# Q and K parts kept in SBUF, rows of maxima sent by transfer, layer norms in groups of four tiles

## The chip, the cores and the metric

One program runs on the eight cores of one Trainium2 chip, one quarter of a batch row's answer to each core, four cores to a batch row. The metric is the device time of the slowest core in microseconds.

## The reference, cut to what matters

Two layers, each an attention followed by (or within) a mixture of experts, on tokens of width 128, 16 heads of 8, 2 rows of 1,024 tokens. Cut to the parts that the kernel's stages compute:

```
x = x + 0.5 * experts0(layernorm(x))            # 8 experts of 512, top 2, capacity
a = layernorm(x)                                # causal attention with a decaying memory
q, k, v = split(a @ qkv_w + qkv_b)
scores = where(s > t, -inf, q @ k.T / sqrt(8))
seq = softmax(scores) @ v
x = x + (seq + gated * mem_val) @ out_w + out_b
x = x + 0.5 * experts0(layernorm(x))            # own batch row from here on
h = layernorm(x)                                # full attention inside a block of its own
u = layernorm(h) * g1 + b1
h = h + softmax(qf @ kf.T / sqrt(8)) @ vf @ Wo + bo
y = h + experts1(layernorm(h) * g2 + b2) ;  x = x + 0.5 * y   # 8 experts, top 1, and one for all
x = x + window_attention(layernorm(x))          # keys within 32 of the query
x = the block of "full" once more, for the core's own two query tiles of 128
```

(The factors are folded into the kernel's coefficients; the order of the stages is the kernel's.)

## The kernel before

The program is a plan of six parts: experts on all 16 tiles of 128 tokens, causal attention (two batch rows, 16 jobs), experts on the own 8 tiles, a block with full attention (8 jobs) and nine expert units, window attention (8 jobs), and the block again with a quarter of the queries (8 jobs). A job is a pair of heads.

**Exact products out of bf16.** Q and K of a stage are projected for all heads at once, a head to 8 partitions, and each is split into three bf16 parts (ScalarE writes the first, VectorE the other two, in `project`). A head's stack for scores has 6 groups of 8 rows: Q parts 0, 0, 1, 0, 2, 1 against K parts 0, 1, 0, 2, 0, 1; three further rows hold the negated row maxima of Q's side (also in three parts) against ones. A job's two heads lie at partitions 0 and 64 of `QS` and `KS` (three buffers), and the matmuls of the two heads take 64 rows each.

**Stacks.** SP stores the parts to DRAM in the stack's order (`q_stack_dram`, `k_stack_dram`, twelve stores to a batch row), waits for them, and loads a job with four transfers of 51 rows. The loads of the first three jobs follow the stores; that of job j + 3 waits until the last scores of job j are made.

**A job** goes through maxima (`max`: scores against all keys, in PSUM, reduced by VectorE), `split` (GpSimd splits the maxima into three parts), `rows` (TensorE transposes them, ScalarE copies three rows to each head's stack), `scores` (made again, transposed, now with the maxima subtracted), exponentials on ScalarE, `values` and `gather`. The order of these events is one list (`Mode.schedule`) that every engine follows for its own part; PSUM has a ring of three pairs of banks for `max`, `scores` and `rows`, so an event waits until the one three before it has left its bank. The lists differ: in the causal and full stages the rows of job j + 1 come before the last scores of job j, in the window stage after them (`scores j.1, max, rows j+1, max, scores j+1.0, values, max, max, scores j+1.1`).

**Exponentials** are kept in four buffers `PT`, three of which lie over `Qp`; ScalarE therefore waits for the stores before a stage.

**Layer norms** (`layer_norm`, VectorE) take the statistics of all tiles, one square root on ScalarE, one reciprocal, then normalize tile by tile; TensorE transposes four tiles as soon as they are there. The block of `full` and `quarter` does two in a row, since its input is itself normalized: LX and then XN.

## Time and profile before

| what | value |
|---|---|
| median of 3 runs | 1490.2 us (1478.25 to 1492.39) |
| profiled execution, its own time | 1492.57 us |
| its span, slowest core | 1490.7 us (cores 1481.9 to 1490.7) |
| granted clock, mean of the cores | 0.870 to 0.874 of full speed |
| busy share: TensorE, VectorE, ScalarE, GpSimd | 78%, 51%, 47%, 8% |
| DMA, mean over the span | 37 GB/s |

Busy shares are of one execution on the slowest core. A stage's limit can't be read from them; the chain of waits and the timeline tell what each stage waits for.

### The profile page before, as it was taken

Reading aid. Unit: us, or ns where it says so; the run is one execution under the profiler, and the core shown is the slowest. Engines: PE = TensorE matmul, PEld = TensorE weight load, DVE = VectorE, ACT = ScalarE, POOL = GpSimd, SP = SyncE. Lnnn points to the kernel's source line nnn. Section 1 sums busy time; section 2 is a strip of 40 time slices with the busy share of each in tenths; the row PEclk is TensorE's granted clock in tenths of the full one; section 3 lists DMA queues with packets and bytes.
Section 4 is the critical chain, followed back from the end, with each engine's and each line's share of the span. In section 5 each row is a group of like instructions: output and inputs, shape, how many; then the busy total and the mean of one; then the engine's idle time right before and its main releaser. Section 6 shows DMA issues by size and latency. Waiting matters only on the chain.

```text
span 1490.7 us, 26782 instructions; the slowest of 8 cores (1481.9 to 1490.7 us)
## 1 busy us (share of the span) xinstructions
PE 1168.6 (78%) x11319; PEld 798.9 (54%) x11319; DVE 757.2 (51%) x1580; ACT 694.4 (47%) x901; POOL 123.9 (8%) x285
## 2 busy tenths in 40 slices
PE   3899997807888888959996388888799946753767
PEld 3799997403444444557995022222599824441347
DVE  5222223678777777553224588784422244354543
ACT  2444443604666666724332077788444314422553
POOL 3000000382200000000000000000000001100100
PEclk9999999857999999968886589999799969856779
DMA  5000000320000000010100300010011031002013
GB/s 125 8 29 15 29 19 1 112 98 13 25 24 25 25 24 25 2 36 15 43 22 0 123 12 13 24 41 1 8 32 41 22 110 49 25 5 82 31 36 96
DMA packets 47722, 54.69 MB, mean 37 GB/s; under 512 B 4721, under 2 KB 28418, under 8 KB 47602
## 3 DMA queue, kind: packets, MB, share of 16 engines
q1 hardware_dynamic: 47602, 52.97, 11.2%
q8 instruction: 90, 1.47, 0.4%
q14 instruction: 30, 0.25, 0.1%
HBM read 37.38 MB, written 15.58 MB: 36 GB/s over the span
## 4 chain that ended last, share of the span: by engine, by line
PE 57%; DVE 20%; DMA 7%; ACT 6%; issue 5%; POOL 2%; SPq 2%; ACTq 0%; DVEq 0%
PE pO L943 17%; PE banks L930 13%; DVE negmax L1756 11%; PE pO L1125 6%; DMA KS<-k_stack_dram 5%; PE banks L1090 3%; PE banks L1068 3%; PE pO L846 2%; PE pO L1139 2%; ACT QS L1437 2%; ACT Qp L1425 2%; PE banks L1190 1%; PE banks L1052 1%; DVE W L1773 1%; PE banks L989 1%
## 5 line engine op out<-in xcount | busy, mean ns | idle before, releaser
L1756 DVE TENSOR_REDUCE negmax<-banks 128x2 f32<-128x1024 f32 (+4 forms) x384 | 398.8, 1065 | 192.5 <-PE banks L1068 102.4
L1346 ACT ACTIVATE hidden<-banks,bias 128x512 f32<-128x512 f32 (+1 forms) x300 | 191.5, 662 | 263.9 <-PE banks L930 260.5
L1425 ACT ACTIVATE Qp<-banks 128x1024 f32<-128x1024 f32 x240 | 244.7, 1025 | 123.7 <-PE banks L1052 81.0
L943 PEld LDWEIGHTS pO<-W,hidden 128*128 128x128 f32 x2256 | 274.9, 200 | 5.5 <-issue 0.6
L943 PE MATMUL pO<-W,hidden 128*128 128x128 f32 x2256 | 275.9, 283 | 0.4 <-issue 0.4
L1637 DVE SCALAR_TENSOR_TENSOR X<-pO,coef,X 128x128 f32<-128x128 f32 x282 | 79.8, 344 | 344.0 <-PE pO L943 344.0
L1068 PE MATMUL banks<-KS,QS 64*128 64x512 bf16 x704 | 136.4, 395 | 126.8 <-DVE negmax L1756 52.4
L930 PE MATMUL banks<-XS,W1S 128*128 128x512 f32 (+1 forms) x900 | 223.8, 400 | 11.2 <-DVE W1S L1665 8.6
L930 PEld LDWEIGHTS banks<-XS,W1S 128*128 128x128 f32 x900 | 166.8, 200 | 41.3 <-issue 7.0
L1068 PEld LDWEIGHTS banks<-KS,QS 64*128 64x128 bf16 x704 | 34.7, 95 | 235.8 <-issue 104.5
L1125 PE MATMUL pO<-Qp,VJ 128*32 128x256 f32 (+1 forms) x2208 | 159.2, 371 | 0.6 <-ACT Qp L1425 0.6
L1090 PE MATMUL banks<-QS,KS 64*128 64x512 bf16 (+3 forms) x768 | 123.7, 354 | 27.0 <-DVE negmax L1756 16.2
L1437 ACT ACTIVATE QS<-banks 3x1024 bf16<-3x1024 bf16 (+1 forms) x80 | 71.0, 887 | 132.7 <-PE banks L1190 131.7
L1425 ACT ACTIVATE PT<-banks 128x1024 f32<-128x1024 f32 x80 | 82.0, 1025 | 54.5 <-PE banks L1052 35.8
L1052 PE MATMUL banks<-halves 64*128 64x64 bf16 (+3 forms) x1216 | 94.4, 237 | 0.0
L1125 PEld LDWEIGHTS pO<-Qp,VJ 128*32 128x32 f32 x2208 | 52.6, 114 | 46.9 <-issue 19.6
L846 PE MATMUL pO<-const,XN 128*128 128x128 f32 x84 | 22.1, 433 | 68.8 <-DVE XN L1539 52.7
L1090 PEld LDWEIGHTS banks<-QS,KS 64*128 64x128 bf16 x768 | 34.0, 96 | 77.0 <-DVE negmax L1756 34.1
L1052 PEld LDWEIGHTS banks<-halves 64*128 64x128 bf16 x1216 | 58.7, 99 | 20.5 <-issue 2.5
L846 PEld LDWEIGHTS pO<-const,XN 128*128 128x128 f32 x84 | 14.9, 216 | 74.4 <-DVE XN L1539 41.6
L1125 PE MATMUL pO<-PT,VJ 128*32 128x256 f32 (+1 forms) x736 | 50.4, 352 | 0.4 <-ACT PT L1425 0.3
L800 POOL CAST negparts<-negmax 128x16 bf16<-128x16 f32 (+1 forms) x40 | 9.7, 242 | 346.0 <-DVE negmax L1760 346.0
(232 smaller groups left out, 973.6 us busy)
## 6 DMA issues: line engine op xcount, KB each, us to landing
W<-in_L_ffn_W_dram SPq DMA_DIRECT2D x64, 256.0 KB, 3.1
KS<-k_stack_dram SPq DMA_DIRECT2D x80, 108.4 KB
k_stack_dram<-Kp SPq DMA_DIRECT2D x30, 272.0 KB, 4.0
QS<-q_stack_dram SPq DMA_DIRECT2D x64, 102.0 KB
q_stack_dram<-Qp SPq DMA_DIRECT2D x24, 256.0 KB, 3.7
X<-in_L_attn_x_dram SPq DMA_DIRECT2D x4, 256.0 KB, 4.9
W<-in_L_ffn_rW_dram SPq DMA_DIRECT2D x4, 256.0 KB, 3.1
hidden<-in_mask_consts_dram SPq DMA_DIRECT2D x4, 128.0 KB
```

The lines of the kernel that those rows point to most:

```text
L846: ins = pe.transpose(bank[:, q * P:(q + 1) * P], a, ident)
L930: ins = pe.matmul(pU[c][:, 0:w], W1S[k][wp][:, c * P:(c + 1) * P], XS[xp][:, blk, 0:w], start=(m == 0), stop=(m == 2))
L943: ins = pe.matmul(y[:, r * P:(r + 1) * P], hidden[u % 2][:, c, r * P:(r + 1) * P], W2[k][:, c, :], start=(c == 0), stop=(c == FC - 1))
L1052: ins = pe.matmul(o[m], selected(hh, m), mask, start=False, stop=(m == 1), skip_group_check=True)
L1068: ins = pe.matmul(o[:, 0:w], Q[:, t * P:(t + 1) * P], K[:, WIN + at:WIN + at + w], start=True, stop=not last, skip_group_check=True)
L1090: ins = pe.matmul(o[:, x:x + count * P], K[:, WIN + kt * P:WIN + (kt + 1) * P], Q[:, q * P:(q + count) * P], start=(x == 0), stop=not caus ...
L1125: ins = pe.matmul(o, w, tiles, start=(c == 0 and m == 0), stop=(c == mode.H - 1), skip_group_check=True)
L1346: act.activation(hidden[u % 2][:, c, 0:w], pU[c][:, 0:w], ACT.Gelu, bias=bias1[k][:, c:c + 1]).then_inc(gelu_done, 1)
L1425: act.activation(PT[at % PT_RING], pair.rearrange("p h f -> p (h f)"), ACT.Exp, scale=SCALE).then_inc(exp_done, 1)
L1437: ins = act.activation(QS[j % BUFFERS][at:at + PARTS, 0:mode.QW], rows[at:at + PARTS, 0:mode.QW], ACT.Copy)
L1637: ins = dve.scalar_tensor_tensor(X[:, t, :], pO[u % 2][:, r * P:(r + 1) * P], coef[:, e, t:t + 1], X[:, t, :], ALU.mult, ALU.add)
L1756: dve.tensor_reduce(dst, src, AX_X, ALU.max, negate=True).then_inc(a_free, 1)
```

## The change

Qp and Kp become one tensor each for the three parts, and nothing lies over them any more (PT has a second buffer of its own and two halves of XN). A load copies straight from the parts: for each head and for Q and for K three transfers, of 24, 16 and 8 rows, out of the head's 8 partitions; a group of rows is a head's 8 dims with up to three parts to each, and on K's side one part is read up to three times. So a job has twelve transfers instead of four. The DRAM stacks, the stores, the waits for them and the constant rows (`fix_rows`) fall away. SP loads Q for two jobs when Q's parts are ready, K for the two when K's are, then the third job, and from there follows the schedule: at `rows` it waits for the rows and sends them, after a job's last scores it loads the job three later.

The parts of the maxima are packed for one transpose; ScalarE copies its result (48 rows of 128, or 12) to `max_rows`, and SP sends 24 (or 6) rows to three partitions of each head's stack. TensorE's bank is free after ScalarE's copy; the job's first scores wait for the transfers. The matmuls of `max` read 48 rows and those of `scores` 51 instead of 64.

`layer_norm` works in groups of four tiles: statistics of the next group, then normalization of the one before, each with its own square root and reciprocal. The doubled norm becomes one pass with 1/sqrt((1 + eps) var + eps^2), and LX is made by GpSimd in `add_out_bias`. The first memory buffer `phiW` moves to another place.

The diff, cut to its core:

```diff
+Q_GROUPS = [(0, 3), (0, 2), (0, 1)]
+K_GROUPS = [(0, 1), (1, 1), (2, 1)]
+GROUP_ROWS = [(0, 3), (3 * DH, 2), (5 * DH, 1)]
...
-        Qp = [sb(f"Qp_{k}", [P, BATCH, SEQ], BF16) for k in range(PARTS)]
-        Kp = [sb(f"Kp_{k}", [P, BATCH, PADDED], BF16) for k in range(PARTS)]
+        Qp = sb("Qp", [P, PARTS, BATCH, SEQ], BF16)
+        Kp = sb("Kp", [P, PARTS, BATCH, PADDED], BF16)
...
-        PT = [Qp[k][:, :, :].rearrange("p b t -> p (b t)").bitcast(F32) for k in range(PARTS)] + [PT_own[:, :]]
+        PT_more = sb("PT_more", [P, SEQ])
+        XN_all = XN[:, :, :].rearrange("p t c -> p (t c)")
+        PT = [PT_own[:, :], PT_more[:, :], XN_all[:, 0:SEQ], XN_all[:, SEQ:2 * SEQ]]
...
-        negparts = sb("negparts", [P, TB, P], BF16)
+        negparts = sb("negparts", [P, 2 * PARTS * TB], BF16)
+        max_rows = [sb(f"max_rows_{k}", [2 * PARTS * TB, P], BF16) for k in range(2)]
...
-            def fix_rows():
-                sp.wait_ge(set_up, 3)
-                n3 = HEADS * PARTS
-                for b in range(BATCH):
-                    sp.dma_start(q_dram[b, :, MAXROW:MAXROW + PARTS, :], KS[1][0:n3, 0:SEQ]).then_inc(fixed_rows, 16)
-                    sp.dma_start(k_dram[b, :, MAXROW:MAXROW + PARTS, :], KS[0][0:n3, :]).then_inc(fixed_rows, 16)
-                sp.wait_ge(fixed_rows, 64)
-                sp.wait_ge(set_up, 4)
             def stacks(mode):
+                def load(j, which):
+                    k, b = j % BUFFERS, 2 * j // HEADS
+                    parts, groups, dst, w = (Kp, K_GROUPS, KS, PADDED) if which else (Qp, Q_GROUPS, QS, mode.QW)
+                    src = 1 if mode.kind == "quarter" and not which else b
+                    for hh in range(2):
+                        at = (2 * j + hh) % HEADS * DH
+                        for (part, count), (row, copies) in zip(groups, GROUP_ROWS):
+                            into = dst[k][STACK * hh + row:STACK * hh + row + copies * DH, 0:w]
+                            held = parts[at:at + DH, part:part + count, src, 0:w]
+                            if count < copies:
+                                held = held.broadcast_to([DH, copies, w])
+                            sp.dma_start(into, held).then_inc(stack_in[k], 16)
+                            n.loads[k] += 1
                 if not n.parts:
-                    fix_rows()
-                def load(j):
-                    k = j % BUFFERS
-                    for hh in range(2):
-                        for dst, src, w in ((QS, q_heads, mode.QW), (KS, k_heads, PADDED)):
-                            sp.dma_start(dst[k][STACK * hh:STACK * hh + LOAD_ROWS, 0:w], src[2 * j + hh, :, 0:w])\
-                              .then_inc(stack_in[k], 16)
-                    n.loads[k] += 4
-                for b in range(mode.batches):
-                    for which, (parts, part_of, dst) in enumerate(((Qp, Q_PART, q_dram), (Kp, K_PART, k_dram))):
-                        n.parts += 1
-                        sp.wait_ge(parts_ready, n.parts)
-                        src, w = (b, PADDED) if which else (1 if mode.kind == "quarter" else b, mode.QW)
-                        for grp in range(6):
-                            rows = HEAD_ROWS[grp]
-                            sp.dma_start(dst[b, :, rows.start:rows.stop, 0:w], parts[part_of[grp]][:, src, 0:w])\
-                              .then_inc(stack_stored, 16)
-                    n.stored += 16 * 12
-                    sp.wait_ge(stack_stored, n.stored)
-                    if b == 0:
-                        for j in range(BUFFERS):
-                            load(j)
-                for j in range(BUFFERS, mode.jobs):
-                    sp.wait_ge(st_ready, n.g + mode.H * (j - BUFFERS + 1))
-                    load(j)
+                    sp.wait_ge(set_up, 3)
+                for which in range(2):
+                    sp.wait_ge(parts_ready, n.parts + which + 1)
+                    for j in range(2):
+                        load(j, which)
+                for which in range(2):
+                    load(2, which)
+                for what, j, x in mode.schedule():
+                    if what == "rows":
+                        n.rows[j % 2] += 2
+                        sp.wait_ge(rows_ready, n.a + j + 1)
+                        rows = PARTS * mode.TQ
+                        for hh in range(2):
+                            at = STACK * hh + ROWS
+                            sp.dma_start(QS[j % BUFFERS][at:at + PARTS, 0:mode.QW].rearrange("m (t q) -> m t q", q=P),
+                                         max_rows[j % 2][rows * hh:rows * (hh + 1), :]).then_inc(rows_in[j % 2], 16)
+                    elif what == "scores" and x == mode.H - 1 and j + BUFFERS < mode.jobs:
+                        sp.wait_ge(st_ready, n.g + mode.H * (j + 1))
+                        sp.wait_ge(parts_ready, n.parts + 2 * (2 * (j + BUFFERS) // HEADS) + 2)
+                        for which in range(2):
+                            load(j + BUFFERS, which)
+                n.parts += 2 * mode.batches
                 n.g += mode.H * mode.jobs
+                n.a += mode.jobs
                 for k in range(BUFFERS):
                     sp.wait_ge(stack_in[k], 16 * n.loads[k])
+                for k in range(2):
+                    sp.wait_ge(rows_in[k], 16 * n.rows[k])
...
+                if mode.kind in ("full", "quarter"):
+                    for t in mode.out_tiles:
+                        ins = pool.tensor_scalar(LX[:, t, :], X[:, t, :], mv[:, t, 0:1], rstd[:, t, 0:1], ALU.subtract, ALU.mult)
+                    link(ins)
...
+                        by_head = negparts[:, 0:2 * PARTS * tq].rearrange("p (h m t) -> p h m t", h=2, m=PARTS)
+                        parts = [by_head[:, :, m, :] for m in range(PARTS)]
...
+            def stacked(k, rows, pair):
+                return [(QS[k][STACK * hh:STACK * hh + rows], KS[k][STACK * hh:STACK * hh + rows], pair[:, hh]) for hh in range(2)]
...
-                heads = [(QS[k][STACK * hh:STACK * (hh + 1)], KS[k][STACK * hh:STACK * (hh + 1)], pair[:, hh]) for hh in range(2)]
+                heads = stacked(k, ROWS, pair)
...
+                heads = stacked(k, ROWS + PARTS, pair)
...
-                            pe.wait_ge(rows_ready, n.rows + j + 1)
+                            n.rows[j % 2] += 2
+                            pe.wait_ge(rows_in[j % 2], 16 * n.rows[j % 2])
...
-                        rows = pair[:, 0].bitcast(BF16)
-                        for t in range(mode.TQ):
-                            ins = pe.transpose(rows[:, t * P:(t + 1) * P], negparts[:, t, :], identb)
-                        ins.then_inc(rows_out, 1)
-                        emptied[m] = rows_ready, n.rows + j + 1
+                        rows = 2 * PARTS * mode.TQ
+                        pe.transpose(pair[0:rows, 0].bitcast(BF16)[:, 0:P], negparts[:, 0:rows], identb).then_inc(rows_out, 1)
...
+            def norm_turn(tiles, gb=None, twice=False):
+                for quad in quads(tiles):
+                    n.var += 1
+                    act.wait_ge(var_ready, n.var)
+                    held = tiles_of(spread, quad)[:, :, 0:1 + twice]
+                    act.activation(held, held, ACT.Sqrt).then_inc(std_ready, 1)
...
-                act.wait_ge(stack_stored, n.stored)
...
-                        rows = pair[:, 0].bitcast(BF16)
-                        act.wait_ge(rows_out, n.rows + j + 1)
-                        for hh in range(2):
-                            at = STACK * hh + MAXROW
-                            ins = act.activation(QS[j % BUFFERS][at:at + PARTS, 0:mode.QW], rows[at:at + PARTS, 0:mode.QW], ACT.Copy)
-                        ins.then_inc(rows_ready, 1)
+                        rows = 2 * PARTS * mode.TQ
+                        act.wait_ge(rows_out, n.splits + j + 1)
+                        act.activation(max_rows[j % 2][0:rows, :], pair[0:rows, 0].bitcast(BF16)[:, 0:P], ACT.Copy).then_inc(rows_ready, 1)
...
-            def layer_norm(src, dst, tiles, signal=True):
-                for t in tiles:
-                    if t % 4 == 0 and n.u == 0:
-                        dve.wait_ge(x_loaded[t // 4], 16)
-                    ins = dve.bn_stats(stats[:, t, :], src[:, t, :])
-                link(ins)
-                for t in tiles:
-                    ins = dve.bn_aggr(mv[:, t, :], stats[:, t, :])
-                link(ins)
-                var = tiles_of(mv, tiles)[:, :, 1]
-                dve.tensor_scalar(var, var, EPS, None, ALU.add).then_inc(var_ready, 1)
-                n.std += 1
-                dve.wait_ge(std_ready, n.std)
-                link(dve.reciprocal(tiles_of(rstd, tiles), tiles_of(std, tiles)))
-                for quad in quads(tiles):
+            def layer_norm(src, dst, tiles, twice=False):
+                def spreads(quad):
                     for t in quad:
-                        ins = dve.tensor_scalar(dst[:, t, :], src[:, t, :], mv[:, t, 0:1], rstd[:, t:t + 1],
+                        if n.u == 0 and t == quad[0]:
+                            dve.wait_ge(x_loaded[t // 4], 16)
+                        ins = dve.bn_stats(stats[:, t, :], src[:, t, :])
+                    link(ins)
+                    for t in quad:
+                        ins = dve.bn_aggr(mv[:, t, :], stats[:, t, :])
+                    link(ins)
+                    var, held = tiles_of(mv, quad)[:, :, 1], tiles_of(spread, quad)
+                    if twice:
+                        dve.tensor_scalar(held[:, :, 1], var, 1.0 + EPS, EPS * EPS, ALU.mult, ALU.add)
+                    dve.tensor_scalar(held[:, :, 0], var, EPS, None, ALU.add).then_inc(var_ready, 1)
+                def normed(quad):
+                    n.std += 1
+                    dve.wait_ge(std_ready, n.std)
+                    link(dve.reciprocal(tiles_of(rstd, quad)[:, :, 0:1 + twice], tiles_of(spread, quad)[:, :, 0:1 + twice]))
+                    for t in quad:
+                        ins = dve.tensor_scalar(dst[:, t, :], src[:, t, :], mv[:, t, 0:1], rstd[:, t, twice:twice + 1],
                                                 ALU.subtract, ALU.mult)
-                    if signal:
-                        ins.then_inc(xn_ready, 1)
-                if not signal:
-                    link(ins)
+                    ins.then_inc(xn_ready, 1)
+                for m, quad in enumerate(quads(tiles)):
+                    spreads(quad)
+                    if m:
+                        normed(quads(tiles)[m - 1])
+                normed(quads(tiles)[-1])
...
-                    layer_norm(X, LX, arg.normed, False)
-                    layer_norm(LX, XN, arg.normed)
+                    layer_norm(X, XN, arg.normed, True)
```

## Rows read from the trace of the kernel before

**Rows 1.** The page's chain of work that ended last, shares by line.

```profile
PE pO L943 17%; PE banks L930 13%; DVE negmax L1756 11%; PE pO L1125 6%; DMA KS<-k_stack_dram 5%; PE banks L1090 3%; PE banks L1068 3%; PE pO L846 2%; PE pO L1139 2%; ACT QS L1437 2%; ACT Qp L1425 2%; PE banks L1190 1%; PE banks L1052 1%; DVE W L1773 1%; PE banks L989 1%
```

**Rows 2.** Timeline, full stage's start: start us, us, engine, [idle <-releaser].

```profile
819.27 3.81 SPq L664 DMA_DIRECT2D q_stack_dram<-Qp  x6
...
823.40 4.96 SPq L664 DMA_DIRECT2D k_stack_dram<-Kp  x6
...
839.85 1.47 PE L1068 MATMUL banks<-KS,QS 64*128 64x512 bf16 x6 [18.32 <-DMA KS<-k_stack_dram]
```

**Rows 3.** Timeline, start of the window stage.

```profile
1204.62 3.76 SPq L664 DMA_DIRECT2D q_stack_dram<-Qp  x6
...
1208.74 4.75 SPq L664 DMA_DIRECT2D k_stack_dram<-Kp  x6
...
1234.53 0.41 PE L1083 MATMUL banks<-QS,KS 64*128 64x64 bf16 x16 [1.52 <-ACT QS L1437]
```

**Rows 4.** Timeline, first maxima of the quarter stage.

```profile
1358.19 1.46 PE L1068 MATMUL banks<-KS,QS 64*128 64x512 bf16 x6 [15.67 <-DMA KS<-k_stack_dram]
```

**Rows 5.** Timeline, jobs of the window stage, SP and TensorE.

```profile
1237.74 0.23 SPq L652 DMA_DIRECT2D QS<-q_stack_dram  x1
...
1238.70 0.30 SPq L652 DMA_DIRECT2D KS<-k_stack_dram  x1
...
1245.66 0.50 PE L1062 MATMUL banks<-KS,QS 64*128 64x192 bf16 x4 [2.48 <-DMA KS<-k_stack_dram]
...
1277.26 0.23 SPq L652 DMA_DIRECT2D QS<-q_stack_dram  x1
...
1282.11 0.41 PE L1083 MATMUL banks<-QS,KS 64*128 64x64 bf16 x16 [1.54 <-ACT QS L1437]
...
1285.92 0.60 PE L1052 MATMUL banks<-halves 64*128 64x512 bf16 x4
```

**Rows 6.** Stretches: us, busy by engine, then PEclk, DMA share, GB/s.

```profile
205.50:207.50 2.00, 2.00 (x17) 1.91 (x16) 0.00 (x0) 1.35 (x2) 0.00 (x0) 1.00 0.68 192
...
821.00:830.00 9.00, 0.53 (x4) 0.32 (x3) 2.21 (x4) 0.69 (x2) 1.20 (x2) 0.66 0.98 332
...
1239.50:1244.50 5.00, 2.15 (x62) 1.12 (x60) 2.09 (x3) 2.62 (x3) 0.04 (x1) 1.00 0.20 77
...
1374.50:1377.50 3.00, 0.66 (x18) 0.38 (x16) 0.93 (x2) 1.19 (x2) 0.82 (x4) 1.00 0.20 75
```

**Rows 7.** Timeline, rows of maxima in a causal job.

```profile
456.86 2.04 ACT L1437 ACTIVATE QS<-banks 3x1024 bf16<-3x1024 bf16 x2 [0.66 <-PE banks L1190]
...
458.96 0.23 PE L1068 MATMUL banks<-KS,QS 64*128 64x128 bf16 x2 [0.94 <-ACT QS L1437]
...
460.10 0.39 PE L1090 MATMUL banks<-QS,KS 64*128 64x512 bf16 x2 [0.61 <-ACT Qp L1425]
```

**Rows 8.** Timeline, rows of maxima in a full job.

```profile
931.53 2.04 ACT L1437 ACTIVATE QS<-banks 3x1024 bf16<-3x1024 bf16 x2
...
933.63 0.39 PE L1068 MATMUL banks<-KS,QS 64*128 64x512 bf16 x2 [1.03 <-ACT QS L1437]
```

**Rows 9.** A small copy (timeline); DMA issues: KB each, us to landing.

```profile
268.77 0.28 ACT L1404 ACTIVATE V<-pO 128x128 f32<-128x128 f32 x1 [0.86 <-PE pO L1025]
...
out_dram<-X SPq DMA_DIRECT2D x1, 128.0 KB, 1.8
...
W<-in_L_ffn_W_dram SPq DMA_DIRECT2D x64, 256.0 KB, 3.1
```

**Rows 10.** Timeline, layer norms: the program's first, then the full stage's.

```profile
10.71 3.26 DVE L1532 TENSOR_SCALAR mv<-mv 128x16 f32<-128x16 f32 x1
...
799.83 1.65 DVE L1526 BATCH_NORM_STATS2 stats<-X 128x6 f32<-128x128 f32 x8
...
802.63 0.20 DVE L1536 RECIPROCAL rstd<-std 128x8 f32<-128x8 f32 x1 [0.28 <-ACT std L1299]
...
808.09 2.14 DVE L1539 TENSOR_SCALAR XN<-LX,mv,rstd 128x128 f32<-128x128 f32 x8
```

66 lines of the change are left out of this document (20 added, 46 removed).

## The prediction

> **What bounds the kernel now.** I read the chain of waits first. Its costliest lines belong to the expert layers (L943, L930), which the change leaves alone; then come the row maxima on the vector engine (L1756), the value products (L1125) and, at 5%, loads of a K stack [rows 1]. So the change can reach the starts of attention stages, the loads, the rows of maxima and the layer norms: a few per cent in all, made of small terms that each have to be placed in a stage.
>
> The timeline places the loads. In the full stage the last Q part is ready when SP begins to store Q at 819.27 us, the last K part at 823.40, and the first maxima start at 839.85 after 18.32 us of an idle TensorE [rows 2]. The window stage repeats this: Q 1204.62, K 1208.74, first scores 1234.53 [rows 3]; so does the quarter stage, with 15.67 us idle [rows 4]. In the causal stage the first maxima wait for the vector engine's work on the memory lines, and nothing is to be had there.
>
> Inside the window stage a job is so short that each load is waited for. The load behind job 0 is issued from 1237.74, the last of its four transfers at 1238.70, and the maxima that need it start at 1245.66 after a wait of 2.48 us [rows 5]. Five such loads begin between 1237.74 and 1277.26 [rows 5]. In the causal and full stages jobs are long and loads early enough; there the stall at the rows of maxima counts: ScalarE copies twice for 2.04 us and TensorE waits 0.94 us (causal) or 1.03 us (full) for the bank [rows 7, 8].
>
> **The pace of the new loads** decides most, and no row shows a copy from SBUF to SBUF. A window load was 2 x (51 x 2,048 + 51 x 2,176) = 431 KB (421 KiB); it becomes 2 x 48 x (2,048 + 2,176) = 406 KB, in twelve transfers of 24, 16 and 8 rows instead of four. While loads ran, the DMA engines were 0.20 busy and moved 77 GB/s, that is three of sixteen engines at 24 GB/s each [rows 6]; the stores that read 128 partitions moved 332 GB/s with all busy [rows 6]. So one end is 406 KB at 332 GB/s, 1.2 us. For the other end: each new transfer reads only eight partitions, and the one row that reads few, 48 partitions of a K stack at 205.5 us, moved 192 GB/s at 0.68 busy, 17.6 GB/s an engine against 20.8 for the stores [rows 6]. Taken per partition that is 4 GB/s, 32 GB/s for eight, 12.7 us a load. I take 7.2 us (56 GB/s), near the middle of the two (6.95) and near the 7.9 us that a load takes now. Below 3.8 us nothing more is gained: four issues take 1.26 us on SP (1237.74 to 1238.70 + 0.30 [rows 5]), twelve 3.8.
>
> Two rules of the Trainium skill bear on this. By the first the sum would be that of the rival "fast copies", by the second that of my forecast.
>
> **The change part by part.**
>
> Layer norms. The full stage's two passes over eight tiles run from 799.83 to 808.09 + 2.14 = 810.23, 10.4 us, 5.2 a pass [rows 10]. Each further group adds an epsilon addition and a reciprocal (0.20) with gaps, about 0.45. One pass in two groups with two more small additions: 6.0, so -4.4. The quarter's ten tiles, scaled: 2 x 6.5 becomes 6.5 + 0.9 + 0.6, -4.9. The expert and causal norms over sixteen tiles have three further groups, and what follows waits for all of them: +1.35 each, for two. The window's norm and the second norm of the full stage: +0.9 together. The first norm of the program is worse: there the epsilon addition took 3.26 us instead of 0.2, from 10.71 to about 14 [rows 10], while GpSimd's string of memsets ran. In groups, the second group's addition comes earlier and meets the same string; two groups' statistics and all sixteen normalizations then follow its end, which is about 1 us sooner (one memset is gone), instead of the sixteen alone: +2.4, between 0 and +4. Sum -3.3. The residual copy that moves to GpSimd (eight small operations) lies beside the projections, where GpSimd idles until V is there; if it were late, the stage would be later by some 3 us.
>
> Starts. The store and the wait for it fall away. Full: loads of Q for two jobs begin at 819.27; with 2.4 us of issue and landing (7.9 us for a load now, of which 431 KB at 77 GB/s are 5.6) and data of 7.0 for Q and 3.7 for the first K, the first maxima start at 832.4 instead of 839.85: -7.5. For the quarter, with a quarter of Q's columns, -8, estimated by the same pattern.
>
> Rows of maxima, causal and full. One transpose and one copy of 128 columns (0.28, as for V [rows 9]) replace eight and two: the bank is free 1.76 us earlier, and the stall of about 1 us goes. What is late next is the transfer: copied at 456.86 + 0.28, two issues on SP (0.30), and landing 1.8 us (the output's store) to 3.1 us (a weight) after issue [rows 9]: 459.3 to 460.6, against 460.10 when the next job's scores start now [rows 7]. I take 1.8, since these are 6 KB each: -0.8 us in 15 jobs, -12; at 3.1 it is +0.5 each. Full: the 1.03 us of seven jobs, -7; behind it the vector engine's reductions are next. On SP the rows of a job come ahead of the load in these stages, and the wait for them holds up nothing that is due.
>
> Window. Here the order on SP is the load first, then the next job's rows, in one queue. The scores of the next job therefore wait for the rows, which wait for a load that nobody needs yet. With S the issue of a load: rows land at S + 2.4 + 7.2 = S + 9.6 if they can't overtake its data, and at S + 5.9 if they can (3.8 of issues, 0.3, 1.8). From the first score part to the end of the second are 4.4 us (1282.11 to 1285.92 + 0.60) [rows 5]. A job becomes 14.0 us, five of them 70; now those five take 1286.5 - 1237.74 = 48.8: +21.2. The start: three loads' data are through at 1204.62 + 2.4 + 21.6 = 1228.6 and with them the first rows, against 1234.53 [rows 3]: -5.9. Sum +15.3. The last jobs have no load ahead and cost as before (2.04 + 0.5 against 0.28 + 0.35 + 1.8).
>
> Quarter. Rows precede the loads. A load of 258 KB at 56 GB/s takes 4.6 us; now 274 KB at 75 GB/s take 3.6 [rows 6]: +1.0 for five, and +1.6 at the last rows, which lie on the chain. With the start: -1.4.
>
> Weights of the following experts now wait on SP behind the last rows, most of a job ahead of their use: nothing.
>
> Sum: -3.3 - 7.5 - 12 - 7 + 15.3 - 1.4 = -15.9 on the profiled execution's 1492.6 us, 1476.7. That execution lies 2.4 above the median of the three; I forecast 1474.
>
> **The rivals.**
>
> Fast copies: a load's data take under 4 us. Full start -12.5, window start -13 and five jobs of 10.3 (+2.7), quarter -8, the rest as above: -53, and 1437 by the median. For it: sixteen engines together, not three, moved 332 GB/s. Against: the row with few source partitions is the slow one [rows 6].
>
> Slow copies, the slower side: if the eight source partitions set the pace, each microsecond of load time costs 5 us in the window's five jobs, 3 at its start and some 6 in the quarter and the full start, about 14. From 8.3 us a load (49 GB/s) the gains are eaten; at 10 us 1513, at 12.7 us 1551. For it: the per-partition figure above; against: three engines alone already moved 77 GB/s.
>
> Late rows: the small transfers land 3.1 us after issue or later, so that a wait on a transfer takes the place of ScalarE's copies. The -12 and -7 are gone, and 2 more come at the ends: 1474 + 12 + 7 + 2 = 1495. For it: a bank wait becomes a wait through SP, queue and landing; against: the output's 1.8.
>
> **How the numbers follow.** Forecast 0.42 (own range 1461 to 1488), fast copies 0.25, slow copies 0.14, late rows 0.14, 0.05 for what I don't see (score matmuls on 48 rows that no longer run two at a time, for one). A change below 1% of 1490, 15 us, is about what a measurement can't tell from none: between 1475 and 1505. The forecast lies on that edge: half of it, and all of the fast copies, 0.47 to 0.48 faster; the other half, most of the late rows and a little of the slow copies 0.35 same; 0.17 slower. A range of 1434 to 1508 leaves out the slower part of the slow copies, some of the unseen and the tail of the fast ones, about 0.2.
>
> **What would show it.** DMA busy share and GB/s during loads: 0.5 busy at about 56 GB/s for the forecast, near 190 for fast copies. Window: scores waiting for a transfer into QS behind twelve load issues, jobs near 14 us. Causal and full: ScalarE's copy near 0.3 us, next scores within 3 us of it. First maxima about 8 us sooner in full and quarter. The program's first transposes ending about 2 us later. The prediction is wrong if the rows overtake the load, or if the starts don't move because another engine is late.

## The result and the profile of the changed kernel

The changed kernel took 1547.84 us in the median of four runs (1544.92 to 1595.48) against 1484.22 of four runs of the kernel before on the same chip: a ratio of 1.042 (95% interval 1.033 to 1.051), slower. The forecast was 1474, the range ended at 1508. Times with disturbed runs among them are compared by their ratio, which leaves those out.

Stage lengths say where the time went. A stage runs here from the first statistics of its norm to those of the next norm, on the slowest core of the profiled execution:

| stage | before, us | changed, us | difference | predicted |
|---|---|---|---|---|
| experts on all tiles | 253.8 | 258.7 | +4.9 | +2.4 |
| causal attention | 398.7 | 394.9 | -3.8 | -10.65 |
| experts on own tiles | 147.3 | 131.6 | -15.7 | +1.35 |
| full attention | 258.7 | 243.5 | -15.2 | -18.9 |
| nine expert units | 132.1 | 132.2 | 0 | +0.45 |
| window attention | 130.5 | 178.4 | +47.9 | +15.75 |
| quarter attention | 116.9 | 150.5 | +33.6 | -6.3 |
| last units | 52.8 | 53.9 | +1.1 | 0 |

(The predicted column is the prediction's terms sorted into these stages: full is norms -4.4, start -7.5, rows -7; quarter is -4.9 and -1.4; the +0.9 of the window's norm and the full stage's second norm are split evenly.) Window and quarter lose 81.5 us, the rest gains 28.7, and of that 15.7 belong to no edit, as the last section shows.

The page's chain of work that ended last, by engine and by line:

```profile
PE 55%; DVE 20%; SPq 12%; DMA 6%; ACT 4%; issue 3%; POOL 2%; DVEq 0%; ACTq 0%
PE pO L932 16%; PE banks L919 12%; DVE negmax L1746 10%; SPq L632 9%; PE pO L1118 6%; DMA QS<-max_rows 4%; PE banks L1083 3%; PE banks L1061 3%; PE pO L1132 2%; SPq L652 2%; PE banks L1041 2%; DVE XN L1526 1%; PE pO L835 1%; DVE W L1763 1%; PE banks L978 1%
```

(SPq is the time in which SP issues transfers.) Before, loads of a K stack stood at 5% [rows 1]. Now SP's queue itself stands at 12%, 9% of it in the line that issues the loads (L632): the time is not in data on the way but in the engine that sends them off.

The timeline of one job of the window stage, SP and TensorE, which answers to [rows 5]:

```profile
1243.82 4.39 SPq L632 DMA_DIRECT2D QS<-Qp  x6
...
1248.26 4.28 SPq L632 DMA_DIRECT2D KS<-Kp  x6
...
1252.58 1.55 SPq L652 DMA_DIRECT2D QS<-max_rows  x2
...
1255.35 0.61 PE L1076 MATMUL banks<-QS,KS 51*128 51x64 bf16 x16 [9.62 <-DMA QS<-max_rows]
...
1263.00 4.39 SPq L632 DMA_DIRECT2D QS<-Qp  x6
```

A load holds SP for 4.39 + 4.28 = 8.7 us without a gap, its rows for another 1.55, the scores start 1.2 us after that, TensorE has then waited 9.62 us, and 7.65 us of work later the next load begins: 19.2 us a job, where a job before took some 10. In the quarter stage the rows go first, and the maxima wait for the load instead:

```profile
1401.27 1.54 SPq L652 DMA_DIRECT2D QS<-max_rows  x2
...
1402.91 4.39 SPq L632 DMA_DIRECT2D QS<-Qp  x6
...
1407.35 4.28 SPq L632 DMA_DIRECT2D KS<-Kp  x6
...
1413.44 0.60 PE L1061 MATMUL banks<-KS,QS 48*128 48x512 bf16 x2 [5.99 <-DMA KS<-Kp]
...
1417.12 1.54 SPq L652 DMA_DIRECT2D QS<-max_rows  x2
```

One job is 1417.12 - 1401.27 = 15.85 us, 10.2 of them issues. Q's six transfers carry a quarter of the columns here and still take 4.39 us, as in the window stage: an issue takes 0.71 to 0.73 us whatever it moves.

The starts of the full and the window stage, which answer to [rows 2, 3]:

```profile
801.03 9.04 SPq L632 DMA_DIRECT2D QS<-Qp  x12
810.11 8.60 SPq L632 DMA_DIRECT2D KS<-Kp  x12
...
816.32 1.46 PE L1061 MATMUL banks<-KS,QS 48*128 48x512 bf16 x6 [14.84 <-DMA KS<-Kp]
...
1189.99 0.50 PE L1055 MATMUL banks<-KS,QS 48*128 48x192 bf16 x4 [7.84 <-DMA KS<-Kp]
```

In the full stage the first maxima come 816.32 - 801.03 = 15.3 us after Q's parts are ready; before it was 839.85 - 819.27 = 20.6 [rows 2]. K's issues stand behind nine microseconds of Q's.

Stretches with loads of the causal, the full and the window stage (us; then busy time by engine, PEclk, DMA share, GB/s), against [rows 6]:

```profile
426.35:427.05 0.70, 0.70 (x10) 0.25 (x12) 0.70 (x4) 0.40 (x2) 0.00 (x0) 1.00 0.39 56
...
862.00:871.00 9.00, 8.24 (x80) 2.86 (x78) 7.11 (x8) 6.51 (x7) 0.29 (x1) 1.00 0.28 42
1244.00:1253.00 9.00, 1.73 (x45) 0.86 (x33) 1.82 (x3) 1.48 (x3) 0.22 (x1) 0.86 0.28 41
```

While one transfer's data run they move 56 GB/s; over a whole load it is 41 or 42, because they pause until the next issue.

### The profile page after: what moved, and what is told of

Read it like the earlier page. It is cut to its first block, busy times and chain, and to the rows that moved or that the text cites. A ratio compares the mean times of both kernels' runs of the same rounds, so it can differ in the third digit from the quotient of the medians.

```text
span 1543.7 us, 26632 instructions; the slowest of 8 cores (1537.3 to 1543.7 us)
## 1 busy us (share of the span) xinstructions
PE 1182.3 (77%) x11087; PEld 790.9 (51%) x11087; DVE 751.1 (49%) x1555; ACT 637.0 (41%) x873; POOL 124.7 (8%) x293
## 4 chain that ended last, share of the span: by engine, by line
PE 55%; DVE 20%; SPq 12%; DMA 6%; ACT 4%; issue 3%; POOL 2%; DVEq 0%; ACTq 0%
PE pO L932 16%; PE banks L919 12%; DVE negmax L1746 10%; SPq L632 9%; PE pO L1118 6%; DMA QS<-max_rows 4%; PE banks L1083 3%; PE banks L1061 3%; PE pO L1132 2%; SPq L652 2%; PE banks L1041 2%; DVE XN L1526 1%; PE pO L835 1%; DVE W L1763 1%; PE banks L978 1%
## 5 line engine op out<-in xcount | busy, mean ns | idle before, releaser
L932 PEld LDWEIGHTS pO<-W,hidden 128*128 128x128 f32 x2256 | 263.1, 192 | 4.8
L932 PE MATMUL pO<-W,hidden 128*128 128x128 f32 x2256 | 263.9, 275 | 0.0
L1410 ACT ACTIVATE XN<-banks 128x1024 f32<-128x1024 f32 x160 | 163.6, 1026 | 176.3 <-PE banks L1041 111.5
L1061 PE MATMUL banks<-KS,QS 48*128 48x512 bf16 x704 | 139.5, 401 | 117.4 <-DMA KS<-Kp 60.0
L1083 PE MATMUL banks<-QS,KS 51*128 51x512 bf16 (+3 forms) x768 | 128.3, 368 | 49.4 <-DMA QS<-max_rows 34.6
L1061 PEld LDWEIGHTS banks<-KS,QS 48*128 48x128 bf16 x704 | 34.8, 95 | 226.9 <-issue 109.4
L1118 PE MATMUL pO<-XN,VJ 128*32 128x256 f32 (+1 forms) x1472 | 108.6, 380 | 0.3 <-ACT XN L1410 0.3
L1410 ACT ACTIVATE PT_more<-banks 128x1024 f32<-128x1024 f32 x80 | 82.0, 1026 | 60.6 <-PE banks L1041 43.9
L1083 PEld LDWEIGHTS banks<-QS,KS 51*128 51x128 bf16 x768 | 33.5, 97 | 112.6 <-DMA QS<-max_rows 46.8
L1041 PEld LDWEIGHTS banks<-halves 64*128 64x128 bf16 x1216 | 61.0, 103 | 20.4 <-issue 3.0
L1118 PE MATMUL pO<-PT_more,VJ 128*32 128x256 f32 (+1 forms) x736 | 55.6, 387 | 0.0
```

Of the source, the lines that this page charges most:

```text
L932: ins = pe.matmul(y[:, r * P:(r + 1) * P], hidden[u % 2][:, c, r * P:(r + 1) * P], W2[k][:, c, :], start=(c == 0), stop=(c == FC - 1))
L1041: ins = pe.matmul(o[m], selected(hh, m), mask, start=False, stop=(m == 1), skip_group_check=True)
L1061: ins = pe.matmul(o[:, 0:w], Q[:, t * P:(t + 1) * P], K[:, WIN + at:WIN + at + w], start=True, stop=not last, skip_group_check=True)
L1083: ins = pe.matmul(o[:, x:x + count * P], K[:, WIN + kt * P:WIN + (kt + 1) * P], Q[:, q * P:(q + count) * P], start=(x == 0), stop=not caus ...
L1118: ins = pe.matmul(o, w, tiles, start=(c == 0 and m == 0), stop=(c == mode.H - 1), skip_group_check=True)
L1410: act.activation(PT[at % PT_RING], pair.rearrange("p h f -> p (h f)"), ACT.Exp, scale=SCALE).then_inc(exp_done, 1)
```

## Experiments

Theory 1 was that the issue of an SBUF to SBUF transfer, 0.65 to 0.77 us of the issuing queue whatever its size, is the loss. Theory 2 was the prediction's own slow rival: the pace of data out of eight partitions. Theory 3 was the place of the rows behind the load in SP's queue. Stage lengths of all runs, as above, and the first maxima after the norm's first statistics:

| kernel | ratio (95%) | causal | full | window | quarter | first maxima: full, window, quarter |
|---|---|---|---|---|---|---|
| before | 1 | 398.7 | 258.7 | 130.5 | 116.9 | 40.0, 34.5, 37.1 |
| changed | 1.042 (1.033 to 1.051) | 394.9 | 243.5 | 178.4 | 150.5 | 31.1, 29.1, 27.8 |
| half_data | 1.040 (1.037 to 1.043) | 395.6 | 239.8 | 176.4 | 146.5 | 30.6, 28.6, 27.2 |
| rows_first | 1.038 (1.033 to 1.042) | 395.1 | 241.9 | 170.6 | 150.6 | 31.1, 29.1, 27.8 |
| rows_by_act | 1.049 (1.043 to 1.056) | 439.0 | 244.2 | 147.6 | 136.9 | 30.6, 28.9, 27.3 |
| k_by_act | 1.070 (1.065 to 1.074) | 455.9 | 277.3 | 158.6 | 116.6 | 26.4, 24.8, 23.4 |
| norms_alone | 1.000 (0.996 to 1.004) | 399.0 | 255.1 | 129.8 | 109.3 | 36.5, 34.9, 30.8 |
| loads_from_dram | 0.987 (0.985 to 0.990) | 394.8 | 240.8 | 137.2 | 109.7 | 32.6, 30.4, 28.2 |
| three_copied | 0.989 (0.985 to 0.993) | 392.5 | 234.8 | 140.4 | 113.1 | 26.4, 25.0, 23.7 |
| twelve_from_dram | 1.028 (1.023 to 1.033) | 397.9 | 245.5 | 165.9 | 130.5 | 35.3, 34.0, 31.4 |
| rows_52 | 0.978 (0.975 to 0.981) | 398.6 | 254.1 | 123.3 | 96.8 | 35.5, 30.3, 33.7 |
| mixed | 0.960 (0.957 to 0.964) | 391.8 | 236.7 | 122.0 | 91.2 | 26.4, 31.5, 28.4 |

For norms_alone the lengths are those of core 0, for twelve_from_dram of core 5.

### Half of the data

```diff
                     parts, groups, dst, w = (Kp, K_GROUPS, KS, PADDED) if which else (Qp, Q_GROUPS, QS, mode.QW)
+                    w = w // 2
```

> Changed kernel, but each of the twelve transfers of a load moves only the left half of its columns (the right halves of the stacks keep what lay there, so the scores are others); number and order of transfers are the same. Theory 1, the issue: an SBUF to SBUF transfer holds SP for 0.65 to 0.77 us whatever its size, 8.7 us a load, and that sets the time: 1548 us as the changed kernel, within 8. Theory 2, the data's pace from eight source partitions, as the rival 'slow copies' had it: a load's data take half as long, which at the prediction's 14 us per microsecond of load should give 40 us or more back: 1510 or less.

Measured: 1554.49 us, a ratio of 1.040, no different from the changed kernel's. SP's queue in the window stage, and a stretch of 18 us with a load in it:

```profile
1260.60 4.39 SPq L633 DMA_DIRECT2D QS<-Qp  x6
1265.04 4.28 SPq L633 DMA_DIRECT2D KS<-Kp  x6
...
1250.00:1268.00 18.00, 9.88 (x169) 6.44 (x169) 4.19 (x7) 2.82 (x4) 1.22 (x5) 0.59 0.07 11
```

Half the bytes, the same 4.39 and 4.28 us of issue, the same time. Theory 2 is out.

### Rows ahead of the load in the window stage

```diff
+                    for ev in events:
+                        if ev[0] == "scores" and ev[2] == mode.H - 1:
+                            held_back.append(ev)
+                        elif ev[0] == "rows":
+                            ordered += [ev] + held_back
+                            held_back = []
+                    events = ordered + held_back
-                for what, j, x in mode.schedule():
+                for what, j, x in events:
```

> Changed kernel, but in the window stage SP sends the next job's rows of maxima ahead of the load that it has to issue anyway. If the rows' place in SP's queue is the main cost of the window stage (theory 3), its five jobs of 19.2 us come down to 10 us each: 45 us off, about 1503. By theory 1 the load's 8.7 us of issue then stand between the rows and the maxima of the job three later instead: jobs of about 14.6 us (1.55 rows, 8.7 issue, 1.8 landing, 2.5 work), some 23 us off, about 1525, and the quarter stage stays as it is. Theory 2 expects the same as theory 1 here.

Measured: 1551.64 us, 1.038; the window stage fell by 7.8 us, not by 23 or 45. Its SP and TensorE:

```profile
1247.91 4.39 SPq L632 DMA_DIRECT2D QS<-Qp  x6
...
1252.35 4.28 SPq L632 DMA_DIRECT2D KS<-Kp  x6
1258.47 0.13 PEld L1066 LDWEIGHTS banks<-KS,QS 48*128 48x128 bf16 x4 [4.73 <-DMA KS<-Kp]
...
1263.32 1.55 SPq L663 DMA_DIRECT2D QS<-max_rows  x2
1264.97 4.39 SPq L632 DMA_DIRECT2D QS<-Qp  x6
```

The wait has moved from the rows to the maxima: a job is 1264.97 - 1247.91 = 17.1 us. From the maxima to the next rows lie 4.9 us, where I had put 2.5. Theory 3 is out as the main cost; the order is worth 2 us a job while the load takes SP 8.7.

### ScalarE sends the rows

```diff
-                        sp.wait_ge(rows_ready, n.a + j + 1)
...
                         act.activation(max_rows[j % 2][0:rows, :], pair[0:rows, 0].bitcast(BF16)[:, 0:P], ACT.Copy).then_inc(rows_ready, 1)
+                        act.wait_ge(rows_ready, n.splits + j + 1)
+                        half = PARTS * mode.TQ
+                        for hh in range(2):
+                            at = STACK * hh + ROWS
+                            act.dma_start(QS[j % BUFFERS][at:at + PARTS, 0:mode.QW].rearrange("m (t q) -> m t q", q=P),
+                                          max_rows[j % 2][half * hh:half * (hh + 1), :]).then_inc(rows_in[j % 2], 16)
```

> Changed kernel, but ScalarE itself sends the rows of maxima on its own queue, behind its copy; SP issues loads alone. Theory 1: window jobs fall from 19.2 to about 11.7 us (8.7 issue, 1.8 landing, 1.2 work; five jobs, -37), quarter jobs from 15.8 to 13 (-14), and ScalarE's 1.5 us of issue costs up to 1 us in each of 22 causal and full jobs: 1500 to 1515. Theory 3 (place in the queue): the same 45 us off in the window, nothing in the quarter: 1503 plus what ScalarE loses. If ScalarE's issues are not hidden in causal and full at all, those stages become slower by about 1.5 us a job.

Measured: 1563.9 us, 1.049, worse than the changed kernel. Window -30.8 and quarter -13.6 against it are near what theory 1 gave (-37 and -14), but the causal stage became 44.1 us longer, 2.9 a job on average over 15 jobs, for 1.5 us of issue. ScalarE in a causal job:

```profile
452.49 0.27 ACT L1413 ACTIVATE max_rows<-banks 48x128 bf16<-48x128 bf16 x1 [0.26 <-PE banks L1176]
452.79 1.50 ACTq L1418 DMA_DIRECT2D QS<-max_rows  x2
...
454.38 1.02 ACT L1403 ACTIVATE PT<-banks 128x1024 f32<-128x1024 f32 x1 [1.63 <-PE pO L1111]
```

Its next exponential starts 0.1 us after the issues end. The 2.9 us are an average over unlike jobs. Two of them, each from one copy of rows to the next (us; busy time by engine, PEclk, DMA share, GB/s):

```profile
582.70:600.90 18.20, 15.88 (x224) 8.34 (x223) 13.74 (x22) 9.97 (x12) 1.12 (x5) 1.00 0.17 24
600.90:623.50 22.60, 20.22 (x223) 10.44 (x221) 13.77 (x22) 10.07 (x11) 1.12 (x5) 0.77 0.15 20
```

At a granted clock of 1.00 a job takes 18.2 us, 0.6 more than in the changed kernel (17.6). With as many matmuls at a mean clock of 0.77, because TensorE was granted half speed for part of it, a job takes 22.6. So the issues themselves are worth some 9 us of the 44 (an estimate, 0.6 in 15 jobs), and most of the rest goes with the lower clock, 0.79 over the stage against 0.87. What lets it fall in one job and not in the next isn't shown. In the full stage, where it hardly fell, the same issues cost about 0.5 us a job (23.4 us against 22.9).

### ScalarE issues K's half of the loads

```diff
-                        for which in range(2):
-                            load(j + BUFFERS, which)
+                        load(sp, mode, j + BUFFERS, 0)
...
                         act.activation(PT[at % PT_RING], pair.rearrange("p h f -> p (h f)"), ACT.Exp, scale=SCALE).then_inc(exp_done, 1)
+                        if x == H - 1 and j + BUFFERS < mode.jobs:
+                            act.wait_ge(parts_ready, n.parts + 2 * (2 * (j + BUFFERS) // HEADS) + 2)
+                            load(act, mode, j + BUFFERS, 1)
```

> Changed kernel, but the K half of each load (six of the twelve transfers) is issued by ScalarE on its own queue, behind the last exponential of the job that frees the buffer; Q stays on SP. Bytes and partitions are the same. Theory 1: a load takes SP 4.4 us and ScalarE 4.3 beside it: window jobs about 14.5 (-23), quarter jobs about 11.5 (-22), starts some 4 us earlier each: 1490 to 1505. Theory 2: the data take as long as before, so nothing is gained: 1540 to 1555.

Measured: 1598.6 us, 1.070. Window -19.8, quarter -33.9 (116.6, the length before), first maxima 4.3 to 4.7 us sooner in all three stages: theory 1's local terms (-23, -22, -4), and theory 2, which expected nothing, is out again. Causal became 61 us longer, full 34. A causal job of ScalarE:

```profile
412.04 4.87 ACTq L594 DMA_DIRECT2D KS<-Kp  x6
...
417.01 1.02 ACT L1411 ACTIVATE XN<-banks 128x1024 f32<-128x1024 f32 x1 [3.95 <-PE banks L1079]
```

4.87 us of issues stand in front of an exponential, and 4.1 us a job (61 / 15) come out on average. The clock has a part in this too: causal jobs took 19.8 to 20.8 us at 0.91 to 0.92 and 23.7 to 24.0 at 0.71 to 0.72.

### The norms alone

```diff
...
-                    layer_norm(X, LX, arg.normed, False)
-                    layer_norm(LX, XN, arg.normed)
+                    layer_norm(X, XN, arg.normed, True)
```

> Kernel before with the layer norm part of the change alone: groups of four tiles, one pass for the doubled norm, LX by GpSimd. The prediction's term was -3.3 us in all: full stage -4.4, quarter -4.9, expert and causal norms +1.35 each, the program's first norm +2.4. The changed kernel's trace has the first stage 4.9 us longer, so I expect that term nearer +5: total between -4 and 0 us, a ratio of 0.997 to 1.000. A rival: the groups let TensorE start earlier in every stage, and the gain is 10 us or more (0.993).

Measured: ratio 0.9998 (0.9955 to 1.004), no difference, as expected. By stages it is a sum of both signs: the first stage 258.9 us against 254.2 on the same core before, full's first maxima 36.5 us after the norm's start against 39.6, quarter's 30.8 against 37.0.

### Loads from DRAM, all else changed

```diff
+                        sp.dma_start(dst[b, :, grp * DH:(grp + 1) * DH, 0:w], parts[:, part_of[grp], src, 0:w])\
+                          .then_inc(stack_stored, 16)
...
-                            sp.dma_start(into, held).then_inc(stack_in[k], 16)
...
+                            sp.dma_start(dst[k][STACK * hh:STACK * hh + ROWS, 0:w], src[2 * j + hh, :, 0:w])\
+                              .then_inc(stack_in[k], 16)
```

> Changed kernel with the stacks stored to DRAM and loaded from there again (stacks of 48 rows, four transfers a job): rows of maxima by transfer, norms in groups, PT beside Qp stay. Theory 1 (the issue of SBUF to SBUF transfers is the whole loss): window and quarter fall back by some 80 us to about their length of before; what stays is the causal and full stages' gain (together some 15 us by the changed kernel's rows at equal starts) less about 1 us a job in window and quarter, where two issues and the landing replace ScalarE's copies: 1475 to 1490, a ratio of 0.985 to 0.997. Rival, late rows: the transfer of the rows costs as much as it gives, 0.997 to 1.005. If the ratio is still above 1.01, something other than the loads' issue is at work.

Measured: 1476.35 us, ratio 0.987 (0.985 to 0.990), within the range of theory 1. The loads alone make the step from 1.042 to 0.987; the rival of late rows is out. SP's queue in the window stage:

```profile
1218.28 0.33 SPq L638 DMA_DIRECT2D QS<-q_stack_dram  x1
...
1219.57 0.42 SPq L638 DMA_DIRECT2D KS<-k_stack_dram  x1
1220.04 1.48 SPq L659 DMA_DIRECT2D QS<-max_rows  x2
```

A load holds SP for 1.7 us. And the first maxima come 32.6, 30.4 and 28.2 us after the norm, within 1.6 us of the changed kernel's: the detour over DRAM costs hardly more than 24 issues.

### Twelve transfers, but from DRAM

```diff
+                            for row, copies in GROUP_ROWS:
+                                sp.dma_start(dst[k][STACK * hh + row:STACK * hh + row + copies * DH, 0:w],
+                                             src[2 * j + hh, row:row + copies * DH, 0:w]).then_inc(stack_in[k], 16)
...
```

> As the run with loads from DRAM, but each load in twelve transfers of 24, 16 and 8 rows, as in the changed kernel; only the source differs from it: DRAM instead of the parts in SBUF. The prediction put twelve issues at 3.8 us, by loads from DRAM. Theory 1a, the source in SBUF makes an issue long: here an issue takes 0.25 to 0.42 us, a load 3 to 5 us of SP, and ten loads on the path cost some 2.5 us each over the run with four transfers: a ratio of 1.00 to 1.01. Theory 1b, any transfer of so few rows holds SP for 0.65 us or more: window and quarter as in the changed kernel, a ratio of 1.03 to 1.045.

Measured: 1531.66 us, 1.028, between both expectations. The cores differ here. The first and the last three issues of a load on core 5, then on core 4:

```profile
1228.98 1.24 SPq L639 DMA_DIRECT2D QS<-q_stack_dram  x3
...
1233.04 1.34 SPq L639 DMA_DIRECT2D KS<-k_stack_dram  x3
```

```profile
1238.71 1.04 SPq L639 DMA_DIRECT2D QS<-q_stack_dram  x3
...
1242.39 1.04 SPq L639 DMA_DIRECT2D KS<-k_stack_dram  x3
```

An issue takes 0.42 us in the median on cores 1, 3, 5 and 7 and 0.31 on the others, within what 1a had, and 1b is out; a load takes SP 5.4 us from end to end on core 5 and 4.3 to 4.7 on core 4. What I had too low is the price of a microsecond on this path. Window and quarter follow the load's time on SP: 1.7 us gives 137.2 and 109.7, 4.3 to 4.7 (core 4) gives 157.6 and 123.2, 5.4 (core 5) gives 165.9 and 130.5, 8.7 gives 178.4 and 150.5. So the count of transfers and the source in SBUF both matter in both stages, in shares that depend on the core: in the window the count makes 28.7 us and the source 12.5 on core 5, but 20.4 and 20.8 on core 4; in the quarter 20.8 and 20.0, but 13.5 and 27.3. Why a source in SBUF makes an issue longer, and why an issue is longer on the odd cores, isn't shown.

### Three jobs copied, the others from DRAM

```diff
+                        for j in range(COPIED):
+                            copy(sp, mode, j, 0)
...
+                for b in range(mode.batches):
+                    for which in range(2):
+                        sp.wait_ge(parts_ready, n.parts + 2 * b + which + 1)
+                        store(b, which)
...
+                for j in range(COPIED):
+                    copy(act, mode, j, 1)
```

> As the run with loads from DRAM, but the first three jobs of each attention stage are copied SBUF to SBUF, Q's transfers issued by SP and K's by ScalarE, and the stores for the later jobs follow on SP. With K on ScalarE the first maxima came 26.4, 24.8 and 23.4 us after the norm's start in full, window and quarter, against 40.0, 34.5 and 37.1 in the kernel before, of which the norms are some 10: so about 26 us less than with loads from DRAM, 1450 to 1465, a ratio of 0.970 to 0.980. Rival: the stores end so late (three jobs' Q issues 13 us, stores 9, landing 4) that the fourth job's load is waited for, and the window gives back about 10 us.

Measured: 1478.57 us, 0.989, no gain over loads from DRAM. The starts came as expected (26.4, 25.0, 23.7), and full is 6 us shorter, but window and quarter give it back. The start of the window stage:

```profile
1195.72 7.42 SPq L644 DMA_DIRECT2D q_stack_dram<-Qp  x6
...
1203.18 6.52 SPq L644 DMA_DIRECT2D k_stack_dram<-Kp  x6
1203.18 0.27 ACT L1451 ACTIVATE max_rows<-banks 48x128 bf16<-48x128 bf16 x1 [20.48 <-issue]
1209.75 1.60 SPq L675 DMA_DIRECT2D QS<-max_rows  x2
1212.65 0.45 PEld L1098 LDWEIGHTS banks<-QS,KS 51*128 51x128 bf16 x16 [13.09 <-DMA QS<-max_rows]
```

It is not the fourth load that waits, as my rival had it: the first job's rows are ready at 1203.45 and stand behind the stores until 1209.75. What the copies won, SP's queue took.

### One row more

```diff
-LOAD_ROWS = ROWS + PARTS
+LOAD_ROWS = ROWS + PARTS + 1
...
+                    sp.dma_start(q_dram[b, :, LOAD_ROWS - 1, :], KS[1][0:HEADS, 0:SEQ]).then_inc(fixed_rows, 16)
+                    sp.dma_start(k_dram[b, :, LOAD_ROWS - 1, :], KS[1][0:HEADS, :]).then_inc(fixed_rows, 16)
```

> Kernel before with one row of zeros more in each head's stack, so that a load takes 52 rows instead of 51; nothing else changes. With 48 rows the loads from DRAM ran wide (first maxima of the full stage 32.6 us after the norm's start, of which the norms explain 4 of the 7.4 us gained); with 51 they kept three engines busy (share 0.20). If the row count is the reason, the loads of 52 rows run at a share of 0.5 or more, starts come 3 us sooner in three stages and the five loads that the window waits for (2.5 us each) lose most of that: -15 to -20 us, a ratio of 0.985 to 0.990. If the loads' pace has another reason, or the stores set the start, no change: 0.997 to 1.003.

Measured: 1463.54 us, ratio 0.978 (0.975 to 0.981), more than expected. A stretch with a load in the window stage:

```profile
1239.00:1242.00 3.00, 2.11 (x46) 1.14 (x35) 2.21 (x3) 2.48 (x4) 0.84 (x4) 1.00 0.46 147
```

147 GB/s at a share of 0.46, against 77 at 0.20 with 51 rows [rows 6]. The quarter stage fell from 116.9 to 96.8 us, the window stage from 130.5 to 123.3: loads were on their paths in the kernel before, and one useless row takes most of that away.

### The parts that paid, together

> Causal and full stage as in the run with three copied jobs (rows of maxima by transfer), window and quarter stage with stacks of 52 rows loaded from DRAM and the maxima's rows copied by ScalarE as in the kernel before; norms in groups but for the program's first, which is one group of 16 tiles again. From stage lengths of the runs so far: first stage 254 us (258 with groups), causal 392, full 235 (258 before), window 122 to 127 (130.5 before, 132 to 140 with transferred rows), quarter 103 to 107 (117 before): 40 to 50 us less than before, a ratio of 0.966 to 0.974. If transferred rows cost the window nothing, it is no better than the run with loads from DRAM (0.987).

Causal and full have three jobs copied, 48-row loads and rows by transfer; window and quarter have 52-row loads and ScalarE's copies:

```diff
+LOAD_ROWS = 52
+DIRECT = ("causal", "full")
...
+                        if mode.kind not in DIRECT:
+                            for hh in range(2):
+                                at = STACK * hh + MAXROW
+                                ins = act.activation(QS[j % BUFFERS][at:at + PARTS, 0:mode.QW], made[at:at + PARTS, 0:mode.QW], ACT.Copy)
...
+                groups = quads(tiles) if n.u else [tiles]
```

Measured: 1438.6 us, ratio 0.960 (0.957 to 0.964), better than expected and the fastest here. The window stage at 122.0 us and the quarter at 91.2 stand against 137.2 and 109.7 with loads from DRAM, where the norms are the same and loads of 48 rows ran at a share of 0.49 (1240 to 1243 us). The main difference left is how the rows are sent: by transfer they cost more than by ScalarE's copies where jobs are short.

## Why the prediction was wrong, step by step

**The step that failed** is in "The pace of the new loads": "Below 3.8 us nothing more is gained: four issues take 1.26 us on SP, twelve 3.8". Twelve take 8.7. The price came from loads out of DRAM with 51 rows, 0.23 to 0.30 us an issue [rows 5]; the new transfers read SBUF and took 0.65 to 0.76. The nearest row was another: the stores read SBUF too, 3.81 us for six and 4.96 for six [rows 2], 0.64 to 0.83 each. By it the twelve would have been 7.6 us or more and the two of the rows 1.3. I used that row for its place in time and not as a price. Even out of DRAM twelve took 4.3 to 5.4 us (twelve_from_dram). I then spent the argument on the pace of the data, 7.2 us within 1.2 to 12.7, and half_data shows that the data decide nothing.

**Window: +15.75 predicted, +47.9 measured.** The mechanism was the predicted one (rows behind a load that nobody needs yet). A job was put at 9.6 us to the landing of the rows and 4.4 of work, 14.0; it took 8.7 + 1.55 + 1.2 = 11.5 and 7.65. The second term is mis-sized as well, and part of it is TensorE's lower clock: 0.66 granted over the stage against 0.80 before, at waits of almost 10 us in each job. rows_first shows that the order alone was not the remedy.

**Quarter: -6.3 predicted, +33.6 measured.** "Rows precede the loads" was right, and I counted 1.0 us more data a load. But a job that took some 10 us before can't hide 10.2 us of issues: the load came onto the path.

**Starts.** Full 8.9 us sooner with the norms (11.9 predicted), quarter 9.4 (12.9): the direction was right; Q's twelve issues of two jobs, 9.04 us, stand ahead of K's. That a store and a load would cost so much more was wrong too: loads_from_dram starts 1.5, 1.3 and 0.4 us later than the copies.

**Rows, causal and full.** Full gained 15.2, of which 8.9 are the start: 6.3 for the rows, 7 predicted. Causal gained 3.8, 12 predicted for its rows; the row that answers to [rows 7]:

```profile
457.46 0.27 ACT L1420 ACTIVATE max_rows<-banks 48x128 bf16<-48x128 bf16 x1 [0.26 <-PE banks L1183]
457.75 1.55 SPq L652 DMA_DIRECT2D QS<-max_rows  x2
...
460.52 0.39 PE L1083 MATMUL banks<-QS,KS 51*128 51x512 bf16 x2 [1.06 <-DMA QS<-max_rows]
```

ScalarE's copy is 0.27 as predicted (0.28), but from its end to the scores it is 2.8 us instead of 2.1, again by the issues (1.55 instead of 0.30). "Late rows" was thus half true in this stage. Even so a job became 0.6 us shorter, of the 0.8 forecast: from one copy of rows to the next it is 17.6 us (457.46 to 475.06) instead of 18.2 (456.86 to 475.01), some 9 us in 15 jobs. What took much of this back is TensorE's clock, for which the prediction has no term:

```profile
601.00:618.60 17.60, 14.87 (x215) 8.05 (x215) 8.71 (x16) 10.52 (x12) 1.11 (x5) 1.00 0.01 3
...
619.10:628.50 9.40, 9.40 (x67) 4.91 (x68) 0.80 (x4) 4.67 (x5) 0.00 (x0) 0.50 0.01 2
```

Just after the last job's scores had waited 2.05 us for their rows (until 617.49), TensorE worked 9.4 us without a pause at half speed; in the kernel before the clock stood at 1.00 at this point of the stage. Eight value products took 1.08 us there (at 623.97 us) and 0.64 at a clock of 1.00 (at 630.83), so this cost an estimated 4 us.

**Norms.** -3.3 predicted; the ratio of norms_alone, 0.9998, can't tell that from nothing. (The quarter's -4.9 is -5.0 by its own terms, which changes nothing.) The first stage was +4.7 on core 0 there, and +4.9 in the changed kernel. Its first gate products start 2.2 us later, near my +2.4 but for another reason than the memsets. The changed kernel, and last the gate products of the kernel before:

```profile
11.59 1.28 ACT L1293 ACT_TABLE_LOAD   x1
...
13.13 0.18 DVE L1524 RECIPROCAL rstd<-spread 128x4 f32<-128x4 f32 x1 [6.05 <-ACT spread L1293]
...
14.37 0.86 DVE L1509 BATCH_NORM_STATS2 stats<-X 128x6 f32<-128x128 f32 x4
...
22.85 6.48 PE L859 MATMUL banks<-gate_w,XT 128*128 128x96 f32 x32 [0.73 <-ACTq L1303]
```

```profile
20.64 3.81 PE L870 MATMUL banks<-gate_w,XT 128*128 128x96 f32 x32 [0.73 <-ACTq L1313]
```

VectorE waits 6.05 us for ScalarE's first root, with half of the statistics still to do behind that wait; ScalarE makes it only after a table load that ends at 12.87. The other 2.7 us lie in the gate products: the same 32 take 6.48 us instead of 3.81, at a granted clock of 1.00 in both. Why stays open.

**The rivals.** "Slow copies" gave 1551 for a load of 12.7 us, near the measured time, but that is luck: it is issue, not the partitions' pace. "Fast copies" is out. The chance of slower by over 1%, 0.17, was too low: an operation that no row shows was bounded in one resource (the data) only.

What the Trainium skill holds on this agrees with the reading. The Trainium skill's Perfetto Trace Analysis (section What "DMA-bound" means) says that a kernel can be bound by the issuing sequencer, whose track is then a solid row of DMA slices that stand for descriptor generation and not for data movement; SP's 4.39 and 4.28 us without a gap, the same with half of the data, fit that. The Trainium skill's section DMA Optimizations on the same page suggests balancing the issues over the engines that can issue; k_by_act shows both sides, quarter -34 us and causal +61.
## What to carry to other kernels

Count the issues of a queue per job and price each by a row with the same kind of source before asking about bytes; an issuing queue that is busy for as long as a job is a bound of its own. A transfer that replaces a copy pays in long jobs and costs in short ones, and whatever is put on SP or ScalarE delays all that stands behind it there. Read the granted clock of a stretch beside its length: with rows sent by ScalarE most of the causal stage's loss went with the clock. Look at the DMA share while loads run: a share as low as 0.20 at an odd row count can be worth more than a rebuilt path.
